# Eight picked tiles per iteration in place of seven in the second layer of a graph network

**Trace summary.** One profiled execution on the slowest core, in us unless ns is written; L12 is line 12 of the kernel. 1 busy time (PEld: TensorE's weight loads), 2 busy tenths in 40 slices (PEclk: granted clock), 3 DMA queues, 4 the chain that ended last, 5 costly groups with the idle time before them and its releaser, 6 DMA issues. The chain is left out here.

```text
span 6403.0 us, 137955 instructions
## 1 busy us (share of the span) xinstructions
PE 6239.2 (97%) x35919; PEld 4929.0 (77%) x35920; DVE 4182.9 (65%) x8264; ACT 4273.1 (67%) x8680; POOL 4515.4 (71%) x4787
## 2 busy tenths in 40 slices
PE   7999999999999999999989999999999999999999
PEld 5777777777777777777777777777777777777777
DVE  6566666666666666666566666666666666666666
ACT  5766666666666666666556666666666666666665
POOL 5777777777777777777736666666666666666665
PEclk8999999999999999999969999999999999999999
DMA  4222222222222222222212222222222222222221
GB/s 113 61 62 61 61 60 61 60 61 61 61 61 61 61 61 60 61 60 61 54 36 48 47 48 47 47 47 47 47 47 48 47 48 47 48 47 48 47 48 44
DMA packets 419774, 351.19 MB, mean 55 GB/s; under 512 B 111219, under 2 KB 377344, under 8 KB 419474
## 3 DMA queue, kind: packets, MB, share of 16 engines
q0 software_dynamic: 152000, 160.05, 12.6%
q1 hardware_dynamic: 118558, 113.68, 6.6%
q10 hardware_dynamic: 149172, 76.95, 4.4%
HBM read 341.78 MB, written 8.46 MB: 55 GB/s over the span
## 5 line engine op out<-in xcount | busy, mean ns | idle before, releaser
L881 PE MATMUL bank<-part_high,owner_hot 125*128 125x512 f32 (+1 forms) x10500 | 4001.7, 389 | 117.5 <-ACT owner_hot L982 112.2
L881 PE MATMUL bank<-part_low,owner_hot 125*128 125x512 f32 (+1 forms) x10500 | 3800.6, 377 | 0.0
L860 POOL DMA_INDIRECT gathered<-projected_rows,index x2500 | 2366.7, 947 | 780.1 <-issue 740.9
L860 POOL DMA_INDIRECT gathered<-hidden_rows,index x2250 | 2127.1, 945 | 964.7 <-issue 552.1
L977 ACT ACTIVATE owner_hot<-owner_in,minus_piece 125x384 fp32r<-125x384 f32 (+2 forms) x5250 | 2180.9, 496 | 337.2 <-PE bank L881 286.0
L881 PEld LDWEIGHTS bank<-part_high,owner_hot 125*128 125x128 f32 x10500 | 1982.6, 189 | 505.9 <-ACT owner_hot L982 126.0
L881 PEld LDWEIGHTS bank<-part_low,owner_hot 125*128 125x128 f32 x10500 | 1985.9, 189 | 332.5 <-issue 0.2
L982 ACT ACTIVATE owner_hot<-owner_hot 125x1792 fp32r<-125x1792 f32 (+1 forms) x750 | 1275.4, 1701 | 23.8
L1128 DVE TENSOR_REDUCE gathered<-placed 128x32 f32<-128x512 f32 x875 | 955.4, 1092 | 74.6
L1003 ACT ACTIVATE messages<-gathered 128x384 f32<-128x384 f32 (+1 forms) x1250 | 528.2, 423 | 676.0 <-DVE gathered L1153 676.0
L1160 DVE TENSOR_TENSOR sums<-sums,bank 97x48 f32 (+1 forms) x1250 | 248.8, 199 | 986.3 <-PE bank L909 641.8
(11 more groups left out here) (119 smaller groups left out, 1900.7 us busy)
## 6 DMA issues: line engine op xcount, KB each, us to landing
edge_r<-in_edge ACTq DMA_DIRECT2D x620, 80.0 KB, 1.9
owner_in<-owner_rows SPq DMA_DIRECT2D x250, 192.0 KB, 3.2
gathered<-projected_rows,index POOLq DMA_INDIRECT x2500
gathered<-hidden_rows,index POOLq DMA_INDIRECT x2250
owner_in<-owner_rows SPq DMA_DIRECT2D x250, 128.0 KB, 3.0
edge_r<-in_edge ACTq DMA_DIRECT2D x620, 40.0 KB
owner_in<-owner_rows SPq DMA_DIRECT2D x250, 64.0 KB, 3.0
projected_rows<-projected SPq DMA_DIRECT2D x25, 168.0 KB
```

The lines of the kernel that those rows point to most:

```text
L860: pool.indirect_dma_start(gathered_rows(k, row)[:, t, :], None, table, bass.IndirectOffsetOnAxis(ap=index[k][:, t:t + 1], axis=0)).then_in ...
L881: last = nc.tensor.matmul(bank[pick_home[home]][:, 0:(b.stop - b.start) * D], pick_hot(pick, j, odd(turn)), part[0:NP, b, :].rearrange("p ...
```

**Timings so far.**

- median of 3 runs: 6404.51 us (6403.65 to 6405.19)
- profiled execution, its own time: 6404.8 us
- its span in the profile: 6403.0 us
- mean granted TensorE clock: 0.987 of full
- TensorE matmuls busy: 6239.2 us, 97%
- TensorE weight loads busy: 4929.0 us, 77%
- VectorE busy: 4182.9 us, 65%
- ScalarE busy: 4273.1 us, 67%
- GpSimd busy: 4515.4 us, 71%

**Task.**

```python
h = maximum(layernorm(x), 0)                       # layer 0
m = maximum(concat([h[src], edge_attr_16]) @ w1a + b1a, 0) @ w1b + b1b
agg = segment_sum(m, dst) / maximum(count, 1)
x = x + maximum(concat([h, agg]) @ w2a + b2a, 0) @ w2b + b2b
h = maximum(layernorm(x), 0)                       # layer 1
x = x + (1 + eps) * h + segment_sum(maximum(h[src] + edge_attr_32, 0), dst)
```

**Change tried.** The table of picks gets an eighth entry, tile 3 of slot 2, for layer 1; each pick's row of owner codes is renumbered so that the rows of a batch of slots lie side by side. The array of codes and its copy in DRAM have eight rows. `w_msg` and `w_self` are allocated only while the preparation runs, and `base_all` lies in a part of `hidden` that layer 0's loop doesn't use. The PSUM banks of layer 1's picks are listed for sixteen picks of two iterations.

```diff
-PICK_TABLE = (Pick(0, 4, 1, 0), Pick(1, 4, 2, 1), Pick(1, 3, 0, 5), Pick(2, 4, 3, 2), Pick(3, 4, 4, 3),
-              Pick(3, 3, 5, 6), Pick(4, 4, 6, 4))
+PICK_TABLE = (Pick(0, 4, 1, 0), Pick(1, 4, 2, 1), Pick(1, 3, 0, 5), Pick(2, 4, 4, 2), Pick(2, 3, 3, 6),
+              Pick(3, 4, 5, 3), Pick(3, 3, 6, 7), Pick(4, 4, 7, 4))
...
-        w_msg = sb("w_msg", [P, GROUP, H1])
-        w_self = sb("w_self", [P, GROUP, H2])
...
-        base_all = sb("base_all", [P, CHUNKS])
...
         def prepare(scope):
...
+            w_msg = sb("w_msg", [P, GROUP, H1], scope=scope)
+            w_self = sb("w_self", [P, GROUP, H2], scope=scope)
...
                         nc.vector.tensor_copy(by_place[:, :, SLOTS:PICK_ROWS],
-                                              sources_by_iter[:, :, 1:4:2, TILES - 2]).then_inc(division, 1)
+                                              sources_by_iter[:, :, 1:4, TILES - 2]).then_inc(division, 1)
...
-                flat = hidden[:, :, :].rearrange("p b f -> p (b f)")[:, 0:hot_cols + placed_cols]
+                hidden_flat = hidden[:, :, :].rearrange("p b f -> p (b f)")
+                flat = hidden_flat[:, 0:hot_cols + placed_cols]
+                base_all = hidden_flat[:, hot_cols + placed_cols:hot_cols + placed_cols + CHUNKS]
...
-                pick_home = [0, 1, 2, 5, 6, 7, 0, 1, 2, 5, 6, 7, 2, 5]
+                pick_home = [0, 1, 2, 5, 6, 7, 0, 1, 2, 5, 6, 7, 0, 1, 2, 5]
```

**Outcome.** The kernel now needs 5.9% more time.

| | before | after |
|---|---|---|
| median | 6404.28 us (6403.23 to 6405.67, 8 runs) | 6779.7 us (6778.73 to 6782.11, 8 runs) |
| profiled span | 6403.0 us | 6779.4 us |
| TensorE matmuls busy | 6239.2 us, 97% | 6614.7 us, 98% |
| VectorE busy | 4182.9 us, 65% | 4412.4 us, 65% |
| ScalarE busy | 4273.1 us, 67% | 4461.5 us, 66% |

The kernel is slower: 375.4 us between the medians, a ratio of 1.0586 with a 95% interval from 1.0575 to 1.0598. The forecast was 6782 us.

What follows compares the result with a forecast made beforehand. The prediction took TensorE to bound layer 1: 6404.5 us before, plus 377 us for the eighth pick's matmuls and 1 us of preparation, gives 6782 us, 8 times in 10 between 6768 and 6796 us.

Steps and rivals of the forecast that it cites:

- TensorE sets the pace of layer 1: Layer 1's loop: TensorE busy in all of 2700 us at full clock, its two lines alone on the chain, 24.65 us per iteration.
- A pick added to a slot that has one costs 3.02 us: Slot 2 in layer 1: stretch grows from 3.18 us (14 matmuls) to 6.20 us (28); 125 iterations make 377 us.
- The dropped gather gives nothing back: GpSimd in layer 1: one gather of 944 ns with about 0.3 us of issue goes, off the chain, saving nothing.
- VectorE and ScalarE do not take over: Layer 1, per iteration: VectorE gains 1.09 and 0.74 us, ScalarE some 1.6 us; both have over 7 us idle.
- Preparation costs 1 us more: Preparation of eight code rows in place of seven: some 1 us more, an estimate.
- The way to the other side: the gathers pace layer 1: Layer 1: gathers at 1.25 us each set the pace; one fewer in 125 iterations gives about 6248 us; chance of faster 0.02.

**Why the prediction was right.**

The main cause of the outcome is the eighth pick's 14 matmuls on TensorE, which was already full in layer 1. One iteration's chain holds only TensorE's two lines of `sum_pieces` and `scatter`, and its length went from 24.65 to 27.66 us; 3.01 us times 125 iterations are 376 us, and the medians lie 375.4 us apart (6404.28 and 6779.7 us). The forecast was 6782 us.

- *TensorE sets the pace of layer 1.* Right. With half of the eighth pick's matmuls taken out, and everything else of the pick left, the kernel took 6592.89 us (one run), 186.8 us less; half of 376 us is 188.
- *A pick added to a slot that has one costs 3.02 us.* Right: the difference between a chain stretch of 28 matmuls (6.20 us) and one of 14 (3.18 us) was the price, 3.02 us forecast and 3.01 us measured. The mean duration of a matmul group would have misled. A 512-column matmul is recorded with 0.39 or 0.40 us, but matmuls overlap and start 0.23 us apart, as two of the kernel before show (start us, us, then engine and operation):

```profile
5001.75 0.40 PE L881 MATMUL bank<-part_low,owner_hot 125*128 125x512 f32 x1
5001.98 0.40 PE L881 MATMUL bank<-part_high,owner_hot 125*128 125x512 f32 x1
```

The profile's two groups of these matmuls have means of 388 and 377 ns in the changed kernel, so counts times means give 7 times 388 plus 7 times 377 ns, about 5.4 us for a pick. The price has to be read as time along the chain.

- *The dropped gather gives nothing back.* Right. With that gather issued all the same, into a spare array, the kernel took 6779.69 us, as without it. The sign ahead of time was GpSimd's wait for TensorE, 216.3 us in 2000 us before, or 2.7 us per iteration; it grew to 512.1 us, or 7.1 us. What the wait is for was told wrongly: it was said to free the buffers that GpSimd writes. By the code, ScalarE's rectifying frees these, and the wait that ends with TensorE is the one in `gathers` on `pieces_summed`, which holds a slot's gathers until the picks of the slots ahead of it are summed. The conclusion stands, since TensorE ends this wait too.
- *VectorE and ScalarE do not take over.* Right. Three of the five slots now have two picks, and their stretches still take the 6.2 us that TensorE alone needs. ScalarE gained 1.5 us per iteration where 1.6 were estimated.
- *Preparation costs 1 us more.* Not confirmed, and too small to matter. No row stood behind this estimate, and with seven picks beside the eight code rows and the moved arrays the kernel took 6405.92 us, a ratio of 1.0003 (0.9993 to 1.0012) to the kernel before.
- *The way to the other side: the gathers pace layer 1.* It was wrong for seven and eight picks, but the limit was near. The kernel before with six picks took 6295.69 us: of TensorE's 376 us only 108.8 came off, because 19 gathers at 1.25 us, which its trace shows back to back, hold the iteration at 23.75 us.

Two limits account for the three counts that were run. TensorE needs 24.65 us for seven picks, which is the measured period itself, and by the kernel before's own chain 3.02 us more or less for each pick: 27.67 us for eight and 21.63 us for six, the last an estimate that no run shows, as the gathers take longer there. GpSimd needs 1.25 us for each of 25 less the picks: 21.25, 22.5 and 23.75 us for eight, seven and six. The larger of the two is the period: 27.67, 24.65 and 23.75 us, against 27.66, 24.65 and 23.78 measured. The change moved work from the engine with slack to the engine without any.

For the matmuls' rate, the Trainium skill's page "TensorE: Matmul & The Clock Gate", in "Back-to-back issue gap", gives N/2.4 + 2.5 ns for an isolated matmul at the full clock, 216 ns for 512 columns. An estimate for a pick from that page's formula is 12 times 216 plus 2 times 56 ns, 2.70 us. The trace has 3.01 us, with 0.23 us from one start to the next, and the measurement decides. The same section also gives about 131 ns per matmul for a sustained stream of weight loads and matmuls of 512 columns. The trace of this stream does not agree with that: it has 0.23 us.

**What to carry to other kernels.**

When work can go to either of two engines, write down each engine's time per iteration as a line in the split, with slopes taken along the chain and not from mean durations, and see which one is the larger now. Moving an item costs the receiving engine's full slope if that engine is already on the chain, and a gain ends where the two lines cross, here between six and seven picks. Idle time of the giving engine that ends on the receiving one is the sign that the split is past the crossing: 2.7 us per iteration with seven picks and 7.1 us with eight, while with six no such wait was longer than the 0.3 us between two gathers.

**What the hardware showed beside it.**

With six picks in the kernel before, TensorE has gaps, and after some of them part of its work runs at half its clock. After an idle time of 2.16 us that ended with the messages, the next pick took 4.78 us in place of 3.18 (chain: start us, us, what):

```profile
5024.01 4.78 PE bank L881 x14
```

The matmuls of that kernel there (start us, us, then engine and operation):

```profile
5023.40 0.61 PE L909 MATMUL bank<-messages 128*32 128x48 f32 x10 [2.16 <-ACT messages L1003]
...
5025.67 0.63 PE L881 MATMUL bank<-part_high,owner_hot 125*128 125x512 f32 x1
5026.09 0.63 PE L881 MATMUL bank<-part_low,owner_hot 125*128 125x512 f32 x1
5026.52 0.63 PE L881 MATMUL bank<-part_high,owner_hot 125*128 125x512 f32 x1
...
5030.28 0.40 PE L881 MATMUL bank<-part_low,owner_hot 125*128 125x512 f32 x1
5030.51 0.40 PE L881 MATMUL bank<-part_high,owner_hot 125*128 125x512 f32 x1
```

The starts are 0.43 us apart and later 0.23 us again. The granted clock of the stretches around it:

```profile
5019.00:5023.40 4.40, 2.24 (x10) 1.51 (x9) 3.51 (x8) 4.15 (x5) 3.18 (x5) 1.00 0.13 30
5023.40:5029.00 5.60, 5.60 (x31) 4.36 (x32) 4.04 (x8) 3.40 (x9) 4.38 (x5) 0.70 0.30 64
5029.00:5036.00 7.00, 7.00 (x46) 5.57 (x43) 3.68 (x11) 2.77 (x6) 5.17 (x7) 1.00 0.21 45
```

The clock was 0.70 in the mean over 5.6 us, a mix of 1.2 and 2.4 GHz, with TensorE busy all the time and an idle time ahead of it. But an idle time of this length did not always bring the lower clock. In the same trace the same place of the loop, after 2.03 us of idle time, ran at the full clock throughout:

```profile
4356.88 0.61 PE L909 MATMUL bank<-messages 128*32 128x48 f32 x10 [2.03 <-ACT messages L1003]
```

```profile
4356.88:4362.48 5.60, 5.60 (x41) 4.51 (x42) 4.03 (x8) 3.43 (x9) 4.38 (x5) 1.00 0.27 64
```

Of the six-pick kernel's 46 idle times of 2.0 us or more on TensorE between 3600 and 6200 us, 28 were followed within 8 us by 512-column matmuls recorded with 0.60 us or more, and 18 were not. Their lengths, 2.0 to 2.2 us, don't tell the two apart, and what does stays open. The page of the Trainium skill named above, "TensorE: Matmul & The Clock Gate", has these two levels in "The HAM clock gate (the "warmup" mystery)", and says that idleness brings the lower one. The trace agrees on the levels, and on idleness in 28 of those 46 cases. The lower clock can be an extra cost of a TensorE that waits. Here it is hidden, since GpSimd holds the pace: over 3600 to 6200 us the granted clock is 0.98, and TensorE still has 7% of idle time.
